# Twelve TensorE transposes per sample written as matmuls with the identity

### Which function is being tuned?

```python
def _forward(x, W1, ln_bias, W2, b2, res_scale):      # part 1, "L0 conv"
    ...
    for b in range(n_blocks):                          # 2 blocks of 4 + 4 + 1 switch layers
        ...
        seq = _switch(seq, W1[b, 2], ln_bias[b, 2], W2[b, 2], b2[b, 2], res_scale[b, 2])
    return seq[:, inv].reshape(B, Wd, Ht, U)           # 16 x 32 x 32 x 48

def _L1_attn_ref(x, Wqkv, bqkv, Wff, bff):             # 6 heads of 8 channels
    qkv = x @ Wqkv + bqkv
    ...
    attn = jnp.einsum('bhnd,bhmd->bhnm', q, k) * D ** (-0.5)
    y = jnp.einsum('bhnm,bhmd->bhnd', attn, v)
    ...
    return y @ Wff + bff

def _L1_ffn_ref(x, W1, b1, W2, b2):
    ...
    h = jax.nn.relu(_qlinear(x, W1, b1))               # 48 -> 192, 8-bit operands
    y = _qlinear(h, W2, b2)                            # 192 -> 48

x = _L0_conv_ref(x, ...)
t = _to_tokens(x)
t = t + _L1_attn_ref(_ln_t(t), ...)
t = t + _L1_ffn_ref(_ln_t(t), ...)
```

### What was edited?

The twelve `transpose` calls that a sample needs (four in `turn_in`, four for the attention, four for the feed-forward part) become `matmul` calls with the same operands: the data as the stationary operand, the identity as the moving one, and the same place in PSUM as the output. Order, semaphores, tiles and all other instructions stay. The transposes of weights, done once, stay transposes.

```diff
     def turn_in(pe, s):
         a, b = sample(xa, s), sample(xb, s)
         for c in range(2):
-            nc.tensor.transpose(turned[:, c * U4:c * U4 + P], a[:, c, :], eye[:, :])
-            done = nc.tensor.transpose(turned[:, c * U4 + P:(c + 1) * U4], b[:, c, :], eye[0:PB, 0:PB])
+            nc.tensor.matmul(turned[:, c * U4:c * U4 + P], a[:, c, :], eye[:, :], start=True, stop=True)
+            done = nc.tensor.matmul(turned[:, c * U4 + P:(c + 1) * U4], b[:, c, :], eye[0:PB, 0:PB], start=True, stop=True)
         done.then_inc(S["tz"], 1)
...
                 for j in range(0, SPOTS, 2):
-                    done = nc.tensor.transpose(norm_ps[:, j * PAD:(j + 2) * PAD],
-                                               norm[:, k, 0, j:j + 2, :].rearrange("p j c -> p (j c)"), eye[:, :])
+                    done = nc.tensor.matmul(norm_ps[:, j * PAD:(j + 2) * PAD],
+                                            norm[:, k, 0, j:j + 2, :].rearrange("p j c -> p (j c)"), eye[:, :], start=True, stop=True)
                 done.then_inc(S["nt_ps"], 1)
...
                 for j in range(0, SPOTS, 2):
-                    done = nc.tensor.transpose(norm_ps[:, j * PAD:(j + 2) * PAD],
-                                               norm[:, k, 1, j:j + 2, :].rearrange("p j c -> p (j c)"), eye[:, :])
+                    done = nc.tensor.matmul(norm_ps[:, j * PAD:(j + 2) * PAD],
+                                            norm[:, k, 1, j:j + 2, :].rearrange("p j c -> p (j c)"), eye[:, :], start=True, stop=True)
                 done.then_inc(S["xt_ps"], 1)
```

### What did one profiled run look like?

The page is one execution under the profiler, slowest core; times in us unless marked ns, Lnnn a source line. Parts: engine busy times, 40 slices in busy tenths (PEclk is TensorE's granted clock), DMA queues, the critical chain, the costliest instruction groups (busy, mean ns, idle before and its releaser), DMA issues. The chain is left out here.

```text
span 1273.3 us, 18438 instructions
## 1 busy us (share of the span) xinstructions
PE 1223.6 (96%) x5742; PEld 955.8 (75%) x5742; DVE 1016.3 (80%) x2122; ACT 933.3 (73%) x1877; POOL 907.9 (71%) x903
## 2 busy tenths in 40 slices
PE   3799999999999999999999999999999998999995
PEld 3587788888788878888788888888888775666663
DVE  1788888888888888888888888888888886466555
ACT  1678787887878787787878788787888774355555
POOL 3377778787877777777877778787899884343443
PEclk7899999999999999999999999999999998555556
DMA  9134344444434443103444344444434400000001
GB/s 217 22 83 116 100 124 116 109 109 119 121 100 123 117 108 100 50 1 99 116 117 116 99 125 121 103 111 118 120 100 124 114 12 1 1 20 20 13 20 32
DMA packets 88412, 112.58 MB, mean 88 GB/s; under 512 B 25579, under 2 KB 75132, under 8 KB 88316
## 3 DMA queue, kind: packets, MB, share of 16 engines
q1 hardware_dynamic: 87052, 107.26, 33.2%
q0 software_dynamic: 1264, 4.15, 1.2%
HBM read 57.89 MB, written 53.48 MB: 87 GB/s over the span
## 5 line engine op out<-in xcount | busy, mean ns | idle before, releaser
L322 ACT ACTIVATE hidden<-hidden,shift,scale 128x256 f32<-128x256 f32 x864 | 431.4, 539 | 176.6 <-DVE shift L450 176.6
L504 POOL TENSOR_TENSOR scale<-power,half_power 128x6 f32<-128x6 f32 x144 | 191.1, 1327 | 158.0 <-DVE power L441 157.2
L456 DVE TENSOR_TENSOR g_l<-hidden,g_h 128x512 fp32r<-128x512 f32 x432 | 294.7, 682 | 2.9 <-ACT g_h L332 2.9
L435 DVE BATCH_NORM_STATS2 stats<-hidden 128x6 f32<-128x512 f32 x432 | 284.4, 686 | 0.3 <-PE hidden L588 0.3
L332 ACT CAST g_h<-hidden 128x512 fp32r<-128x512 f32 x432 | 253.8, 588 | 21.8 <-ACT hidden L322 0.4
L511 POOL TENSOR_TENSOR xb_hl<-xb,xb_hl 64x512 fp32r<-64x512 f32 (+1 forms) x168 | 190.7, 1140 | 70.5 <-DVE shift L450 45.3
L518 POOL TENSOR_TENSOR xa_l<-xa,xa_h 128x512 fp32r<-128x512 f32 (+1 forms) x168 | 192.6, 1153 | 11.3
L600 PE MATMUL switched<-g_h,w2a_h 128*128 128x512 f32 x432 | 173.9, 403 | 4.8 <-ACT g_h L332 3.4
L609 PE MATMUL switched<-g_l,w2b 128*128 128x512 f32 x432 | 172.6, 399 | 0.4
L607 PE MATMUL switched<-g_h,w2b 128*128 128x512 f32 x432 | 172.0, 398 | 0.0
L601 PE MATMUL switched<-g_h,w2a_l 128*128 128x512 f32 x432 | 172.0, 398 | 0.0
(11 more groups left out here) (129 smaller groups left out, 1958.3 us busy)
## 6 DMA issues: line engine op xcount, KB each, us to landing
swap<-new_a SPq DMA_DIRECT2D x64, 512.0 KB, 2.8
xa<-swap SPq DMA_DIRECT2D x128, 192.0 KB, 3.2
swap<-new_b SPq DMA_DIRECT2D x64, 256.0 KB, 3.5
xb<-swap SPq DMA_DIRECT2D x64, 192.0 KB, 4.0
xa<-swap SPq DMA_DIRECT2D x64, 128.0 KB, 3.5
xb<-swap SPq DMA_DIRECT2D x64, 64.0 KB, 3.7
tok<-in_x_dram SPq DMA_DIRECT2D x32, 96.0 KB, 3.5
out_dram<-o SPq DMA_DIRECT2D x32, 96.0 KB, 2.3
```

The costliest lines, as they stand in the source:

```text
L322: nc.scalar.activation(hidden[:, k, t, :].rearrange("p (l b) -> p b l", b=2)[:, b], hidden[:, k, t, :].rearrange("p (l b) -> p b l", b=2)[ ...
L435: nc.vector.bn_stats(stats[:, k, t, :, :].rearrange("p b s -> p (b s)"), hidden[:, k, t, :]).then_inc(S["stat"], 1)
L456: nc.vector.tensor_tensor(g_l[:, k, t, :], hidden[:, k, t, :], g_h[:, k, t, :].bitcast(F32), ALU.subtract).then_inc(S["gl"], 1)
L504: nc.gpsimd.tensor_tensor(scale[:, st.slot(), :], power[:, st.slot(), :], half_power[:, :], ALU.pow).then_inc(S["rstd"], 1)
```

### How fast was the old version?

| | |
|---|---|
| median of 3 runs | 1276.82 us (1276.31 to 1279.1) |
| the profiled execution: its own time, its span | 1275.29 us, 1273.3 us |
| TensorE busy | 1223.6 us (96% of the span), 5742 matmuls |
| VectorE busy | 1016.3 us (80%) |
| ScalarE busy | 933.3 us (73%) |
| GpSimd busy | 907.9 us (71%) |
| mean granted TensorE clock | 0.914 |

### Faster or slower?

The edit saved 3.0% of the run time.

The kernel with the twelve matmuls takes 1238.54 us (median of 4 runs, 1236.42 to 1241.32), the kernel before 1277.07 us (1276.31 to 1279.1, 4 runs). The ratio is 0.9697 with a 95% interval of 0.967 to 0.9724: 3.0% faster. In every comparison here a run that is more than 1.5% above the fastest run of its kernel counts as slow and is left out of the ratio. The profiled execution took 1236.66 us, with a span of 1234.6 us and a mean granted clock of 0.975, against 0.914 before.

What follows compares the result with a forecast made beforehand. TensorE was taken to set the attention turn of 11.63 us, at clock 0.50. At full clock a turn was estimated at 8.6 us; some 13 turns saving 3.0 us each, 39 us in all, gave 1238 us, range 1222 to 1262 us.

Steps and rivals of the forecast that it cites:

- That the clock would rise: Attention part: without transposes TensorE's granted clock should rise early from 0.50 to 1.00.
- the case against: Attention part: waits between short matmuls keep the clock at 0.50; 13 turns at +2.0 us, about 1303 us; slower 0.13.
- Why it would rise: Attention part: transposes seem to hold the clock down, since it rose to 1.00 in the first turn without turn-in transposes.
- The price of the new instructions at the lower clock: Per turn at 0.50: 128-column matmul 0.49 us against 0.26 us; eight add 1.84 us, the turn-in's four about 0.15 us.
- The turn at the full clock: Attention turn: TensorE about half of 13.6 us, 6.8 us; VectorE 6.8 us; with gaps from chains between engines, 8.6 us.
- The start of the sum: Attention turn at the lower clock: 11.63 us grows to 13.6 us with the twelve matmuls.
- The count: Attention part: some 13 full turns save 3.0 us each, 39 us in all; first turns and last change little.

### Why was the prediction right in its time, and where its reasons failed?

**The main cause.** The kernel takes 1238.54 us, where 1238 us was forecast, and is 38.5 us faster because the matmul work that was added brings TensorE's granted clock in the attention part from 0.50 (1.2 GHz) to 1.00 (2.4 GHz) at about 1101 us, some 30 us into that part, and the clock then stays up. Eleven full turns fell from 11.63 to 8.43 us each (35.2 us) and the one behind them from 10.41 to 7.07 us (3.3 us). That the clock is the cause and the instructions themselves are only a cost is shown by a kernel that had the matmuls for the first six samples and the old transposes for the other ten: its later turns, with exactly the old instructions, took 7.37 us at 1.00, and the kernel 1229.59 us.

**That the clock would rise** was forecast, and it did: 1.00 in every stretch from 1120 to 1220 us, against 0.50 before. That waits between short matmuls would hold it down was the case against. The traces don't bear that out: in the kernel before TensorE was busy for 20.00 of 20 us at 0.50, and in the kernel with matmuls for six samples only it was busy for 17.77 of 20 us at 1.00.

**Why it would rise** was said wrongly. The step was that transposes hold the clock down, read from one turn of the kernel before, in which the turn-in was missing and the clock rose. With nine of the twelve transposes left out and nothing put in their place the clock stayed at 0.50 (9.65 us a turn), also in the turn without a turn-in; with only the turn-in changed, so fewer transposes, it stayed at 0.50 too (12.80 us a turn, 1290.49 us), also in the turn without a turn-in, whose instructions are those of the turn that the forecast was read from; with all twelve kept and the matmuls added it rose (10.23 us a turn, 1268.13 us). What lifts the clock is added matmul work, but not any: the eight or only the first four matmuls into `norm_ps` did it, the four of the turn-in didn't. Once the clock is up, transposes don't bring it down. Why it rose in that one turn of the kernel before is open.

The Trainium skill, "TensorE: Matmul & The Clock Gate", Part 4, says that in transpose mode the full clock doesn't engage. The runs agree as far as a rise is concerned, since only kernels with added matmuls rose early. They differ if it is read as a state: at 1.00 the transposes ran at the full clock, four of them in 0.56 us against 1.04 us at 0.50.

**The price of the new instructions at the lower clock** was right for the eight into `norm_ps` (0.49 us each forecast; in the kernel with only these eight changed, four took 2.01 us at 0.50) and too small for the turn-in (0.15 us more forecast for its four; with only these changed they took 2.52 us against 1.35 us, so 1.17 us more). A steady turn at 0.50 would have been about 11.63 + 1.9 + 1.2 = 14.7 us, not 13.6 us, and the case against the forecast dearer than it said; no kernel here ran that way, so that is an estimate.

**The turn at the full clock** came out at 8.43 us for a forecast of 8.6 us, but by luck: two errors cancel. TensorE's own work was put at half of 13.6 us, 6.8 us, and the rest at gaps between engines. It needed nearly all of the turn, with a wait of 0.15 us. The start of the sum lacked 1.1 us at the lower clock, most of it in the turn-in, and the short matmuls don't halve: the sixteen records of the Gram product go from 1.50 to 0.86 us, the sixteen of the product into `mixed` from 1.88 to 1.02 us, the sixteen 8-bit ones into `y_ps` from 0.64 to 0.42 us. The Trainium skill, "Perfetto Trace Analysis", Transposes, asks to do transposes as transposes and not as matmuls. At one and the same clock the trace agrees, 0.56 against 1.08 us for four; for the kernel as a whole the clock outweighs it.

**The count** of turns (13 at 3.0 us, 39 us) was near: twelve of them gained 3.2 to 3.3 us, and the first three together nothing (the fourth sample's Gram product starts at 1107.64 us, and at 1107.11 us before), since the clock came up for good only at about 1101 us.

**What stays open** is which property of the matmul work counts. Four 128-column matmuls behind the Gram product were enough (1228.15 us); four in the turn-in, two of them on 64 rows with 64 columns, were not. In the four kernels with plain matmuls in place of the first four transposes into `norm_ps`, the clock rose for good during that run of matmuls or at its end, between 1101 and 1113 us; why there isn't shown. With the eight into `norm_ps` alone the four times lay between 1234.35 and 1273.03 us, so the gain is not certain even where the profiled execution has it.

### What carries over to other kernels?

A TensorE that is busy all the time can still sit at its lower clock: read the granted clock of the stretch before pricing any instruction there. If it is low, try a little more real matmul work at the start of the stretch or in a fraction of its places, and change no more than the rise needs: four of twelve gave 1228.15 us, all twelve 1238.54 us. Run it several times: with eight of twelve one run in four took 1273.03 us. When one stretch suggests why a clock moved, take the suspected thing away and also add the other thing beside it; here the first did nothing, and the second did it.

### What did the runs show of the hardware?

- The same instruction list ran steadily at two speeds: 11.63 us a turn at a granted clock of 0.50 and 7.37 us at 1.00, with TensorE busy throughout in the first.
- Adding twelve matmuls a turn and removing nothing left the kernel 7.5 us below the median of the kernel before (1268.13 us in one run, against 1275.58 us), because the clock rose.
- In the turn-in, where tiles of 128 and 64 rows alternate, four f32 matmuls took 2.52 us in a steady turn at 0.50, while four 128 x 128 ones in a row took 2.01 us; the cause of the difference wasn't tried.
- At 1.00 the short f32 matmuls take 54% to 57% of their time at 0.50, and the 8-bit ones with 48 columns 66% (0.42 against 0.64 us), not half.
